# Flamingo block with gated cross attention: transposed scores from raw keys, with the maximum subtracted in PSUM

**Trace summary.** One profiled execution on the slowest core, in us unless ns is written; L12 is line 12 of the kernel. 1 busy time (PEld: TensorE's weight loads), 2 busy tenths in 40 slices (PEclk: granted clock), 3 DMA queues, 4 the chain that ended last, 5 costly groups with the idle time before them and its releaser, 6 DMA issues.

```text
span 297.2 us, 7934 instructions
## 1 busy us (share of the span) xinstructions
PE 278.1 (94%) x2159; PEld 270.5 (91%) x2159; DVE 258.9 (87%) x828; ACT 188.7 (64%) x373; POOL 224.6 (76%) x464
## 2 busy tenths in 40 slices
PE   0678999999999999999999999999999999999995
PEld 0577999999999999999999999999999999999884
DVE  2887799999999999999999999999999998786852
ACT  1125767686676768686766767676866767676621
POOL 1558887978979797988889797989889797942330
PEclk9999999999999999999999999999999999999999
DMA  5650504031232314041332314040322300010000
GB/s 161 155 150 0 149 18 132 3 107 58 74 93 71 93 18 146 0 119 45 73 91 71 93 57 107 0 136 28 88 75 71 93 18 20 2 35 2 18 19 19
DMA packets 21471, 20.08 MB, mean 68 GB/s; under 512 B 2960, under 2 KB 17232, under 8 KB 21456
## 3 DMA queue, kind: packets, MB, share of 16 engines
q1 hardware_dynamic: 16384, 17.80, 21.6%
q10 hardware_dynamic: 5072, 2.10, 2.5%
HBM read 17.80 MB, written 2.10 MB: 67 GB/s over the span
## 4 chain that ended last, share of the span: by engine, by line
PE 49%; POOL 25%; issue 12%; DVE 10%; POOLq 1%; ACT 1%; SPq 0%; DVEq 0%
PE u_ps L497 16%; POOL norm L375 12%; PE t_ps L485 8%; POOL rstd L349 6%; PE s_ps L472 5%; PE s_ps L470 5%; PE s_ps L471 5%; PE s_ps L512 4%; DVE neg_s L868 2%; PE m_ps L537 2%; POOL rstd L357 2%; PE m_ps L541 1%; DVE k_lo L855 1%; POOL xb L388 1%; DVE x L924 1%
## 5 line engine op out<-in xcount | busy, mean ns | idle before, releaser
L375 POOL TENSOR_SCALAR norm<-raw,neg_mean,rstd 128x128 f32<-128x128 f32 (+1 forms) x200 | 105.7, 544 | 4.7 <-POOL rstd L349 4.1
L497 PE MATMUL u_ps<-norm,pt 128*128 128x128 f32 (+1 forms) x832 | 108.4, 276 | 0.0
L497 PEld LDWEIGHTS u_ps<-norm,pt 128*128 128x128 f32 (+1 forms) x832 | 100.3, 192 | 0.1
L653 ACT ACTIVATE pt<-t_ps 128x512 f32<-128x512 f32 (+1 forms) x128 | 64.2, 519 | 45.7 <-PE t_ps L485 44.7
L868 DVE TENSOR_SCALAR_CACHE_REDUCE neg_s<-s_ps 128x1604 f32<-128x1604 f32 x32 | 60.6, 1893 | 16.0 <-PE s_ps L472 15.9
L485 PE MATMUL t_ps<-ident,probs 128*128 128x128 f32 (+1 forms) x416 | 63.6, 273 | 0.5 <-ACT pt L653 0.5
L662 ACT ACTIVATE probs<-neg_s,neg_max 128x1601 f32<-128x1601 f32 x32 | 52.2, 1630 | 5.4 <-DVE neg_s L868 4.6
L789 DVE BATCH_NORM_STATS2 stats<-raw 128x6 f32<-128x128 f32 (+1 forms) x208 | 48.9, 277 | 5.3 <-DMA raw<-in_ctx 5.2
L485 PEld LDWEIGHTS t_ps<-ident,probs 128*128 128x128 f32 (+1 forms) x416 | 49.3, 141 | 2.1 <-ACT pt L653 1.0
L470 PE MATMUL s_ps<-k_hi,q_hi 128*128 128x402 f32 x128 | 47.1, 368 | 1.4 <-DVE neg_s L868 1.0
L472 PE MATMUL s_ps<-k_hi,q_lo 128*128 128x402 f32 x128 | 44.2, 345 | 0.0
(11 more groups left out here) (84 smaller groups left out, 353.4 us busy)
## 6 DMA issues: line engine op xcount, KB each, us to landing
raw<-in_ctx SPq DMA_DIRECT2D x15, 512.0 KB, 3.6
raw<-in_ctx SPq DMA_DIRECT2D x18, 256.0 KB, 3.5
xq<-in_x SPq DMA_DIRECT2D x16, 128.0 KB, 3.0
xres<-in_x SPq DMA_DIRECT2D x16, 128.0 KB, 2.7
out_x<-result ACTq DMA_DIRECT2D x16, 128.0 KB, 3.1
raw<-in_ctx SPq DMA_DIRECT2D x16, 32.5 KB
raw<-in_ctx SPq DMA_DIRECT2D x16, 1.5 KB
w_raw<-in_L_ffn_W_r SPq DMA_DIRECT2D x1, 64.0 KB, 3.7
```

Of the source, the lines that this page charges most:

```text
L375: last = nc.gpsimd.tensor_scalar(norm[p][0:r, t, :], raw[p][0:r, t, :], neg_mean[p][0:r, t:t + 1], rstd[p][0:r, t:t + 1], ALU.add, ALU.mult)
L497: last = nc.tensor.matmul(u_ps[:, 0:D], pt[g][0:r, j * P:(j + 1) * P], norm[c.parity][0:r, tile, :], start=(tile == 0), stop=(tile == KT - 1))
L653: nc.scalar.activation(pt[g][0:r, 0:n], bank[0:r, 0:n], ACT.Copy).then_inc(p_evac, 1)
```

**Starting point.**

| what | value |
|---|---|
| time, median of 3 runs | 299.47 us (298.89 to 299.8) |
| the profiled execution's own span | 297.2 us |
| TensorE matmul busy | 278.1 us (94%) |
| VectorE busy | 258.9 us (87%) |
| GpSimd busy | 224.6 us (76%) |
| ScalarE busy | 188.7 us (64%) |
| DMA moved | 20.08 MB, mean 68 GB/s |
| granted TensorE clock, mean | 0.998 |

**Task.**

```python
q = _layernorm(_layernorm(x), ln1_w, ln1_b)
k = _layernorm(ctx, ln2_w, ln2_b)
v = _layernorm(ctx, ln3_w, ln3_b)
probs = softmax(einsum('bqd,bkd->bqk', q, k) / inv_scale_factor, axis=2)
x = x + tanh(g_xattn) * _layernorm(einsum('bqk,bkd->bqd', probs, v), ln4_w, ln4_b)

y = _layernorm(x)
y_prev = y shifted down by one token, zero first
xr = mu_r * y + (1 - mu_r) * y_prev
xk = mu_k * y + (1 - mu_k) * y_prev
x = x + tanh(g_ffn) * sigmoid(xr @ W_r.T) * (relu(xk @ W_k.T)**2 @ W_v.T)
```

**Change tried.** The host hands the kernel further copies of its inputs: the context padded to 13 whole tiles, once in tiles with keys on partitions and once transposed; x transposed; the feed-forward matrices transposed. No normalised keys are formed any more. The query is multiplied by a matrix built from ln1, ln2 and the scale, in which the mean over the width is projected out, so that raw transposed keys can be used; the factor rstd of each key is applied later, on partitions. Scores lie with 128 keys on partitions and 256 queries along the row, as three products of 256 columns for each of 13 key tiles, two tiles to a PSUM bank. VectorE keeps a running maximum over the tiles, joins two of them, and, after a transpose, reduces to one maximum per query. This is split into rounded parts, transposed to rows, and multiplied with rows that hold the negative standard deviation of each key, which subtracts the maximum from the scores in PSUM. ScalarE forms the exponentials tile by tile with the scale rstd; they are already laid out for the second product. The values get a column of ones, so the sum of the exponentials comes out of the same product. ScalarE forms the values and the copies of raw keys to high parts, GpSimd the low parts. `keep_clock_up` and the split by query tile near the end are gone.

The core of the diff:

```diff
-            def transpose_probs(c, t, g):
-                ...
-            def transpose_keys(c, g):
-                ...
             def scores(c, i):
+                if i < BANKS and not c.first(1):
+                    pe.wait_ge(exp_done, c.shift(-1).upto(KT, i + BANKS + 1 if i + BANKS < KT else i + 1))
+                if i >= BANKS:
+                    pe.wait_ge(top_steps, c.upto(KT, i - BANKS + 1))
+                nc.tensor.matmul(at, k_hi[p][:, keys], q_hi[p][:, :], start=i < BANKS, stop=False, skip_group_check=True)
+                nc.tensor.matmul(at, k_hi[p][:, keys], q_lo[p][:, :], start=False, stop=False, skip_group_check=True)
+                nc.tensor.matmul(at, k_lo[p][:, keys], q_hi[p][:, :], start=False, stop=True,
+                                 skip_group_check=True).then_inc(scores_done, 1)
+            def shift_scores(c, i):
+                nc.tensor.matmul(at, std_rows[c.parity][group, slot * P:(slot + 1) * P], top_rows[group, :],
+                                 start=False, stop=True, skip_group_check=True).then_inc(shifted, 1)
+            def pv(c, t, i):
+                last = nc.tensor.matmul(u_ps, probs[c.parity][0:r, i, t * P:(t + 1) * P], values[c.parity][0:r, i, :],
+                                        start=i == 0, stop=i == KT - 1, skip_group_check=True)
...
+            def iteration(b):   # TensorE
+                for i in range(0, 2):
+                    do(scores, b, i)
+                do(transpose_std, b)
+                do(scores, b, 2)
+                do(transpose_y, old)
+                for i in range(3, 8):
+                    do(scores, b, i)
+                do(queries, nxt)
+                for i in range(8, 11):
+                    do(scores, b, i)
                 do(receptance_and_key, old)
+                for i in range(11, KT):
+                    do(scores, b, i)
+                for i in range(0, 4):
+                    do(pv, prev, 1, i)
+                do(transpose_tops, b)
+                for i in range(4, 9):
+                    do(pv, prev, 1, i)
+                do(transpose_top_cols, b)
+                for i in range(9, KT):
+                    do(pv, prev, 1, i)
+                for i in range(0, BANKS):
+                    do(shift_scores, b, i)
+                for lo in (0, 3):
+                    for i in range(lo, lo + 3):
+                        do(pv, b, 0, i)
+                    for i in range(lo, lo + 3):
+                        do(shift_scores, b, i + BANKS)
+                for i in range(6, 8):
+                    do(pv, b, 0, i)
+                do(transpose_queries, nxt)
+                for i in range(8, 12):
+                    do(pv, b, 0, i)
                 do(value, old)
+                do(pv, b, 0, 12)
...
+            def make_values(c, i):   # ScalarE
+                nc.scalar.activation(values[p][:, i, 0:D], raw[p][:, i, :], ACT.Identity, bias=shift_v[p][:, i:i + 1],
+                                     scale=rstd[p][:, i:i + 1]).then_inc(v_done, 1)
+            def exponentials(c, i):
+                nc.scalar.activation(probs[p][0:r, i, :], scores_at(i)[0:r, :], ACT.Exp,
+                                     scale=rstd[p][0:r, i:i + 1]).then_inc(exp_done, 1)
+            def iteration(b):
+                ...
+                do(gate_and_relu, old)
+                do(zero_half, b)
+                if not (b.known and b.n == -1):
+                    for n in range(NC):
+                        do(high_keys, nxt, n)
+                do(copy_top_rows, b)
                 do(exponentials, b, 0)
                 do(attention_out, prev, 1)
+                for i in range(1, 9):
+                    do(exponentials, b, i)
+                do(high_queries, nxt)
+                for i in range(9, KT):
+                    do(exponentials, b, i)
                 do(attention_out, b, 0)
...
+            def maximum(c, i):   # VectorE
+                if i < 2:
+                    nc.vector.tensor_scalar(tops[i][:, :], scores_at(i), rstd[p][:, i:i + 1], None,
+                                            ALU.mult).then_inc(top_steps, 1)
+                    return
+                nc.vector.scalar_tensor_tensor(so_far[0:r, :], scores_at(i)[0:r, :], rstd[p][0:r, i:i + 1],
+                                               so_far[0:r, :], ALU.mult, ALU.max).then_inc(top_steps, 1)
+            def iteration(b):
+                for i in range(0, 5):
+                    do(maximum, b, i)
+                do(token_difference, old)
+                do(maximum, b, 5)
+                do(mix, old, 0)
+                do(maximum, b, 6)
+                do(mix, old, 1)
+                for i in range(7, KT):
+                    do(maximum, b, i)
+                do(join_maxima, b)
+                do(statistics, new, range(0, 2))
+                do(split_maximum, b)
+                do(statistics, new, range(2, 5))
                 do(invert_sums, prev, 1)
+                do(statistics, new, range(5, RAW_CUT))
                 do(times_w3, prev)
+                do(standard_deviations, nxt)
                 do(plus_b3, prev)
+                do(query_bias, nxt)
+                ...
+                do(add_residual, prev)
+                do(low_queries, nxt)
+                ...
```

More of the change, by code:

```diff
@@ L21 @@
 KT = -(-SK // P)
[L22 to L33, removed]
+KR = SK - (KT - 1) * P
+KP = KT * P
+NS = KT + QT
+DV = D + 1
+BANK = 512
+BANKS = 7
+CHUNKS = ((0, 5), (5, 9), (9, KT))
+NC = len(CHUNKS)
+RAW_CUT = 7
+GROUPS = 4
+SLOTS = -(-KT // GROUPS)
+SHIFT_ROWS = 3
 EPS = 1e-5
@@ L50, in exists, with first @@
         return not self.known or 0 <= self.n < B
+    def first(self, k):
+        return self.known and self.n < k
     def upto(self, per_batch, done):
@@ L231, in o_step, with scores_at @@
[L231 to L241, removed]
+        def scores_at(i):
+            half = i // BANKS
+            return s_ps[i % BANKS][:, half * SQ:(half + 1) * SQ]
@@ L244, in _, with chunk_of, row_group, load_raw @@
+        def chunk_of(i):
+            return next(n for n, (lo, hi) in enumerate(CHUNKS) if lo <= i < hi)
+        def row_group(i):
+            return slice(32 * (i % GROUPS), 32 * (i % GROUPS) + SHIFT_ROWS)
         @block.sync
         def _(sp):
-            def load_head(c):
+            def load_raw(c, first_part):
                 p = c.parity
[L248 to L256, removed]
@@ L273, in load_xres, with load_keys @@
-            def load_xres(c):
-                if not (c.known and c.n < 2):
+                tiles, done = (slice(0, RAW_CUT), raw_a_in) if first_part else (slice(RAW_CUT, KT), raw_b_in)
+                if not c.first(2):
+                    sp.wait_ge(v_done, c.shift(-2).upto(KT, tiles.stop))
+                sp.dma_start(raw[p][:, tiles, :], ctx[c.n, :, tiles, :]).then_inc(done[p], 16)
+            def load_keys(c):
+                if not c.first(2):
+                    sp.wait_ge(k_low, c.shift(-2).upto(NC, NC))
+                sp.dma_start(ct[c.parity][:, :], ctx_t[c.n]).then_inc(ct_in[c.parity], 16)
@@ L489, in pv @@
-            def pv(c, t, g):
-                if g == 0 and not (c.known and c.n == 0 and t == 0):
-                    pe.wait_ge(u_done, c.upto(QT, t))
-                pe.wait_ge(p_evac, c.upto(QT * NG, t * NG + g + 1))
-                for j, tile in enumerate(group_tiles(g)):
-                    r = rows(tile)
-                    last = nc.tensor.matmul(u_ps[:, 0:D], pt[g][0:r, j * P:(j + 1) * P], norm[c.parity][0:r, tile, :],
-                                            start=(tile == 0), stop=(tile == KT - 1))
-                last.then_inc(pv_done, 1)
@@ new lines, in transpose_std, with queries @@
+            def transpose_std(c):
+                pe.wait_ge(std_steps, c.upto(3, 3))
+                if not c.first(1):
+                    pe.wait_ge(u_done, c.shift(-1).upto(QT, 1))
+                transpose(n_ps[:, 0:P],
+                          std_cols[:, :, :].rearrange("p r i -> p (r i)"), True).then_inc(std_transposed, 1)
+            def queries(c):
+                pe.wait_ge(xt_in[c.parity], c.loads(16))
+                if c.first(1):
+                    pe.wait_ge(q_consts, Q_STEPS)
+                else:
+                    pe.wait_ge(std_evac, c.upto(1, 0))
+                for t in range(QT):
+                    last = nc.tensor.matmul(n_ps[:, t * DV:(t + 1) * DV], xt[c.parity][:, t * P:(t + 1) * P],
+                                            q_matrix[:, :], start=True, stop=True, skip_group_check=True)
+                last.then_inc(qx_done, 1)
@@ L525, in transpose_y, with transpose_queries @@
+            def transpose_queries(c):
+                pe.wait_ge(zq_done, c.upto(1, 1))
+                if not c.first(1):
+                    pe.wait_ge(exp_done, c.shift(-1).upto(KT, BANKS))
+                for t in range(QT):
+                    last = transpose(half_ps[:, t * P:(t + 1) * P], zq[:, t, 0:D], True)
```

(52 more changed lines are left out.)

996 lines of the change are left out of this document (439 added, 557 removed).

**Forecast.** VectorE's 14 us plus a 2.5 us wait in the maximum's chain made 16.5 us per batch, adding 13 us over 13 batches; with start and drain, minus lighter first and last batches, 299.5 + 10 = 309 us, between 287 and 327.

**After the run.** The kernel now needs 76.2% more time.

The changed kernel takes 527.23 us (median of four runs, 526.5 to 527.61), against 299.2 us (median of four) before on the same chip. The ratio is 1.762, with a 95% interval of 1.759 to 1.765.

The account below looks back on a forecast made before the run.

Parts of the forecast that it names:

- So the period is about 14 + 2.5 = 16.5 us: Steady batch: VectorE's busy time of about 14 us plus 2.5 us waiting behind the joined maximum, one us more than before.
- 15.49 us for a batch before: Steady batch of the kernel before, as the prediction read it: TensorE busy for 15.28 us, VectorE for 14.48.
- the 13 us that I added for 13 batches: Whole run: a period one us longer over 13 or so full batches adds 13 us.
- The estimate of 14.3 us for TensorE: TensorE per batch: 39 short score products for 24 long ones, 13 shift products and a few transposes, 14.3 us.
- The chain behind the maximum: From joined maximum to previous attention output, about 4.5 us; VectorE has some 2 us of work there, then stands.
- A running maximum was to cost at most 0.415 us: VectorE: 13 running maxima over 128x256 from PSUM per batch, 0.415 us each, at most 5.4 us together.
- VectorE's work was to be about 14 us per batch: VectorE per batch: long minimum passes and low keys go, maxima and joining come; busy time hardly falls, to about 14 us.
- The start was to cost less than 2 us: Start of the kernel: keys are loaded twice before it has the statistics, put below 2 us.

**Why the prediction was wrong.**

**The direction was right, the size was not.** I forecast 309 us, between 287 and 327; the kernel took 527.2 us. The main cause of the loss is that a batch became a round trip in which the engines take turns. It takes 30.8 us in place of 16.5, while no engine is busy for more than 23 us of it. Of the 228 us, 77.3 were the raw loads behind 12 small DMAs in the sync queue: with these loads issued by ScalarE and nothing else changed the kernel took 449.9 us. A further 61.4 us went when, on top of that, the maximum was left out and the second value product (that of the second query tile) was put ahead of the next scores: 388.5 us. Either of the two without the other gave 455.0 and 533.1. The last 89 us are open; the later start and the longer drain are part of them, and in the changed kernel these two cost 33 us together.

**The step that failed: "So the period is about 14 + 2.5 = 16.5 us".** It took VectorE's busy time, added the one wait that I saw in its order, and assumed that TensorE's and ScalarE's parts would run beside it. The period was 30.8 us, with VectorE busy for 17.1 of it: 13.7 us of waiting in place of 2.5. The parts do not run beside each other. VectorE waits for the end of the first value product of a batch (that of the first query tile) before it finishes the batch before, and takes the next maxima only after that. In the changed kernel the stretch from the first shift product to the end of the first value product alone was 11.2 us (254.5 to 265.7 us), and VectorE was busy for 5.6 us of it. A sum over one engine is a lower bound; the period is the longest loop through all of them.

**The comparison started from a wrong batch.** I took 15.49 us for a batch before, with TensorE busy for 15.28 and VectorE for 14.48. The window was short by six score products: the distance of one operation over ten batches is 16.52 us, with TensorE busy for 16.4 and VectorE for 15.6. So my 16.5 us was no slower than the kernel before, and the 13 us that I added for 13 batches came from the window alone. By its own mechanism the prediction said about "same"; it said "slower" because of the window, and that this came true was luck.

**A wait that the prediction did not see.** The prediction has no word on the sync queue. The raw loads of batch b+2 stand there behind the 12 DMAs that spread the standard deviations, 0.54 us each, and VectorE's first statistics stand between the joined maximum and its reduction. It waited 5.2 us there per batch, 72.4 us in all. With the statistics moved behind VectorE's other work the kernel took 470.3 us. The diff held both facts.

**The clock was left out.** The estimate of 14.3 us for TensorE took the full clock. In the kernel before the granted clock was 0.998 in the mean, with TensorE busy for 16.4 of 16.5 us. After the change TensorE waits for several us per batch, the granted clock was 0.50 through the phase of exponentials, and its mean was 0.751; TensorE was busy for 22.8 us per batch. With the raw loads issued by ScalarE, 12 products per batch that change nothing were put into the short gaps: the mean clock went from 0.841 to 0.964 and the time from 449.9 to 435.1 us, net of what they cost. With the waits left in and 22 idle products in the long gap of the changed kernel, the clock rose to 0.887 and the time fell only to 501.6 us. So the clock made the loss larger, but these runs do not make it the main cause.

**The chain behind the maximum was sized well and judged wrongly.** I put 4.5 us from the joined maximum to the previous attention output. In the run with the raw loads issued by ScalarE it was 5.0 us (209.3 to 214.4 us), 0.7 of them the wait for the raw context; in the changed kernel it was 10.3 us, 5.35 of them that wait. But the prediction made this chain the reason for the loss. In the order of the changed kernel it is not: with the raw loads moved and the maximum left out the kernel took 455.0 us, no less than the 449.9 us with it. The chain of that run goes round through the second value product and the layer norms, 25.7 us per batch. With that product out of its place, 144.6 us hang on the maximum (533.1 against 388.5 us).

**The prices of single operations held only in part.** A running maximum was to cost at most 0.415 us; it lasted 0.476 us, but one started every 0.40 us. VectorE's work was to be about 14 us per batch and was 17.1. The start was to cost less than 2 us, and the first score product came 11.9 us later (30.1 in place of 18.2 us). The drain, for which the prediction gave no price, was 21.5 us longer.

**What to carry to other kernels.**

When a change rewrites the order of several engines, do not sum one engine. Take the batch before as the distance of one operation over several batches, and not as a window set by eye. Then follow one batch round until it meets itself, through every in-order queue, the DMA queues too, and through every shared PSUM bank; the longest such round is the period. Where two rounds are about equally long, removing one shows nothing, and only a square of runs (neither, one, the other, both) tells what each is worth. Keep loads that an engine waits for ahead of small DMAs in a queue, and never put work that waits for a load between two steps of the critical chain.

**What the runs showed of the hardware that was not expected.**

- A small DMA cost its queue as much as a large one here. The spreads move 2 KB each and started 0.54 us apart on the sync queue, 6.5 us for 12; the load of 832 KB ahead of them took 0.35 us of the queue, and the next DMA started 0.47 us after it. "DMA: Bandwidth & Descriptors" of the Trainium skill, section "Anatomy of one DMA", puts the dispatch by the sequencer at about 50 ns and calls the fixed cost one of completion; that is told of DMAs issued by GpSimd. For this queue the measured spacing decides.
- On ScalarE a scale or a bias that differs by partition had a price of its own. Exponentials of 128x256 with such a scale started 0.39 us apart (eight in 3.21 us); with one fixed scale they started 0.27 us apart (three in 0.93 us). That is why five values of 128x128 with a scale and a bias per partition, 0.39 us apart (2.03 us), were hardly cheaper than exponentials of twice the width. Width does count: a copy of 128x128 out of PSUM took 0.26 us, one of 128x256 0.37 us.
- A VectorE product of two SBUF operands, 128x256, took 0.42 us at its best in the kernel before. In the run with the idle products around the shift products it took 1.31 us where it began at 207.31 us, while GpSimd formed the low keys from 204.34 to 208.34 us; in the changed kernel its median was 0.93 us. "SBUF — State Buffer" of the Trainium skill, section "SBUF: two separate sides", says that such an instruction and a GpSimd instruction that reads SBUF exclude each other for their whole length. The trace agrees: it ended 0.3 us after GpSimd did.
- The clock fell even where the long gap was filled: with 22 idle products in it, it was still 0.50 from 217 to 229 us. Before that TensorE had been busy for 1.33 and 1.23 us of two stretches of 2 us. In the run that had the raw loads moved, nine idle products around the shift products and three later, the mean was 0.964.
